# Attention with q and k in three column blocks and a masked block-diagonal k, and another order of the embedding stage's transfers

### Which function is being tuned?

```python
h = concat([patch_embed(x), txt])              # 32 sequences, 16 + 77 = 93 tokens, 192 channels
h = h + attn0(layernorm(h)); h = h + moe0(layernorm(h))
h = h + mixer(layernorm(h)); h = h + block1(layernorm(h))   # block1: norm, attention, norm, MoE

# attn0: 12 heads of 16
global_max_x = jnp.abs(x).max(axis=(0, 1))     # over all 32 sequences
max_weight = jnp.abs(qkv_weight).max(axis=0)
channel_scale = _round_ln_pow2(global_max_x ** ALPHA / max_weight ** (1.0 - ALPHA))
qkv = (x / channel_scale) @ (qkv_weight * channel_scale).T + qkv_bias
out = softmax(q @ k.T * scale) @ v; out = out @ proj_weight.T + proj_bias
```

### Which lines change?

In both attentions the head padding goes: the weight columns become three blocks of 128 for q and k (q of heads 0 to 7; k of heads 0 to 7; then 64 columns of q and 64 of k for heads 8 to 11), and the weights shrink from 960 to 576 columns. A head no longer begins at a multiple of 32 partitions, so k's rows go into kbd 64 rows at a time, four times for each group of heads, each time multiplied by a 0/1 column of a mask that says which rows belong to head j. ScalarE writes the first group, VectorE the other two. In the embedding stage all four text groups are first on SyncE's queue, then the image chunks (moved there from ScalarE's queue), the text rows of H and the weights; ScalarE takes all text groups before the image tokens, and VectorE's order is changed to match.

```diff
+                text(1)
+                sp.dma_start(k.ident[:, :], a["c_ident"]).then_inc(unit_in, 16)
+                text(2)
+                text(3)
+                sp.dma_start(bp[:, :], a["tok_b"]).then_inc(fixed_in, 16)
+                for c in range(KC):
+                    sp.dma_start(emb[:, c, :], a["emb"][:, c, :]).then_inc(chunk_in[c], 16)
                 for q in range(B):
                     for row, p, t, n in rows_of(q * L + NP_, NTXT):
                         sp.dma_start(k.H[p:p + n, t * D:(t + 1) * D], a["txt"][q, row:row + n, :]).then_inc(joined, 16)
-                text(2)
-                text(3)
-                sp.dma_start(*aw.loads[1]).then_inc(weight_in[1], 16)
+                for c in range(2):
+                    sp.dma_start(*aw.loads[c]).then_inc(weight_in[c], 16)
...
-                largest_weight(0, 128)
                 spread_of(1)
                 scale_of(1)
                 largest(0)
                 spread_of(2)
                 scale_of(2)
                 largest(1)
+                spread_of(3)
+                scale_of(3)
+                largest(2)
                 spread_of(IMAGE)
                 scale_of(IMAGE)
-                spread_of(3)
-                scale_of(3)
+                largest(3)
                 spread_of(OWN)
-                largest(2)
-                largest_weight(1, D1)
-                largest(IMAGE)
+                largest_weight(0, 128)
                 scale_of(OWN)
...
-                for c in range(KC):
-                    act.dma_start(emb[:, c, :], a["emb"][:, c, :]).then_inc(chunk_in[c], 16)
...
-                root(0)
-                sizes(0)
-                root(1)
-                sizes(1)
+                for g in TEXT:
+                    root(g)
+                    sizes(g)
                 for m in range(NPT):
                     act.wait_ge(mm, m + 1)
                     act.activation(tok[:, NTT + m, :], k.PS[:, m, 0:D], ACT.Copy).then_inc(ev, 1)
-                root(2)
-                sizes(2)
                 root(IMAGE)
                 sizes(IMAGE)
-                root(3)
-                sizes(3)
                 root(OWN)
...
-    WQK = 2 * NC * 128
+    WQK = 3 * 128
...
                 def keep_k(c):
 
-                    v.wait_ge(s["k_mm"], c + 1)
-                    for j in (2, 3):
-                        r = slice(32 * j, 32 * j + 32)
-                        src = k.PS[r, KB[c], 0:GT].rearrange("p (s l) -> p s l", s=SPG)
-                        ins = v.tensor_copy(kbd[r, c, :, j, :], src)
+                    v.wait_ge(s["k_mm" if c < 2 else "r_mm"], 1)
+                    for j in range(4):
+                        ins = v.tensor_scalar(kbd[ROWS[c], c, :, j, :], keys_of(c), share_of(c, j), None, ALU.mult)
                     ins.then_inc(s["k_ev_v"], 1)
...
-                for c in range(NC):
-                    q_or_k(0, c)
-                    if smooth and c == 1:
-                        pe.wait_ge(s["smoothed"], 4)
-                    q_or_k(1, c)
+                block_of(0)
+                block_of(1)
+                if smooth:
+                    pe.wait_ge(s["smoothed"], 4)
+                block_of(2)
...
-        return np.concatenate([heads32(w[0:D]), heads32(w[D:2 * D]), w[2 * D:3 * D]], axis=0).T
+        return np.concatenate([w[0:128], w[D:D + 128], w[128:D], w[D + 128:2 * D], w[2 * D:3 * D]], axis=0).T
```

### What does the profiler show before the change?

One profiled execution on the slowest core, in us unless ns is written; L12 is line 12 of the kernel. 1 busy time (PEld: TensorE's weight loads), 2 busy tenths in 40 slices (PEclk: granted clock), 3 DMA queues, 4 the chain that ended last, 5 costly groups with the idle time before them and its releaser, 6 DMA issues. The chain is left out here.

```text
span 473.9 us, 8520 instructions; the slowest of 8 cores (469.0 to 473.9 us)
## 1 busy us (share of the span) xinstructions
PE 437.0 (92%) x3107; PEld 331.6 (70%) x3107; DVE 287.0 (61%) x685; ACT 249.0 (53%) x507; POOL 163.2 (34%) x120
## 2 busy tenths in 40 slices
PE   4835999999999999999999999999899989999995
PEld 3724679777777777777766656568867967788884
DVE  1667584575555555555667999969558565445443
ACT  1644455544444444444368966746254547566662
POOL 3000069200552656649303613140039010244440
PEclk9676998799999999999999999999999879999998
DMA  8910794004499998540030300000085000567600
GB/s 178 262 38 1 201 259 93 0 1 114 138 315 295 291 287 279 136 96 0 2 135 0 102 0 1 1 1 1 0 200 151 2 8 1 118 147 167 156 1 26
DMA packets 26254, 49.81 MB, mean 105 GB/s; under 512 B 3747, under 2 KB 18956, under 8 KB 25572
## 3 DMA queue, kind: packets, MB, share of 16 engines
q1 hardware_dynamic: 25074, 46.94, 37.8%
q10 hardware_dynamic: 1138, 2.32, 1.8%
HBM read 48.92 MB, written 0.29 MB: 104 GB/s over the span
## 5 line engine op out<-in xcount | busy, mean ns | idle before, releaser
L1230 DVE TENSOR_TENSOR ex_lo<-PS,ex_hi 128x372 bf16<-128x372 f32 x108 | 58.8, 545 | 70.8 <-ACT ex_hi L1185 70.3
L853 POOL TENSOR_TENSOR ex_ul<-ex_f 128x1536 bf16<-128x1536 f32 (+1 forms) x18 | 39.2, 2177 | 135.3 <-DMA ex_fd<-ex_down_dram 135.3
L1135 PE MATMUL PS<-ex_fd,ex_hi 128*124 128x192 bf16 x324 | 80.5, 249 | 0.9 <-DVE ex_lo L1230 0.9
L1137 PE MATMUL PS<-ex_fd,ex_lo 128*124 128x192 bf16 x324 | 80.0, 247 | 0.0
L1136 PE MATMUL PS<-ex_dl,ex_hi 128*124 128x192 bf16 x324 | 78.9, 244 | 0.0
L1185 ACT ACTIVATE ex_hi<-PS 128x372 bf16<-128x372 f32 x108 | 51.9, 481 | 38.5 <-DVE PS L1216 37.0
L1114 PE MATMUL PS<-ex_xh,ex_f 128*128 128x372 bf16 x168 | 54.4, 324 | 0.9 <-issue 0.8
L1117 PE MATMUL PS<-ex_xr,ex_f 128*128 128x372 bf16 x168 | 54.8, 326 | 0.0
L1118 PE MATMUL PS<-ex_xr,ex_rl 128*128 128x372 bf16 x168 | 54.7, 326 | 0.0
L1116 PE MATMUL PS<-ex_xh,ex_ul 128*128 128x372 bf16 x168 | 54.6, 325 | 0.0
L1115 PE MATMUL PS<-ex_xl,ex_f 128*128 128x372 bf16 x168 | 54.5, 324 | 0.0
(11 more groups left out here) (312 smaller groups left out, 879.2 us busy)
## 6 DMA issues: line engine op xcount, KB each, us to landing
ex_f<-ex_up_dram SPq DMA_DIRECT2D x28, 384.0 KB, 8.5
ex_fd<-ex_down_dram SPq DMA_DIRECT2D x18, 576.0 KB, 10.3
ex_f<-ex_up_dram SPq DMA_DIRECT2D x10, 768.0 KB, 7.3
ex_f<-ex_up_dram SPq DMA_DIRECT2D x16, 192.0 KB, 6.3
mm_wr<-mm_wr_dram SPq DMA_DIRECT2D x1, 2304.0 KB, 15.6
mm_wr<-emb_dram ACTq DMA_DIRECT2D x6, 352.0 KB, 16.4
mm_wi<-mm_wi_dram SPq DMA_DIRECT2D x2, 1024.0 KB, 12.7
mm_wo<-mm_wo_dram SPq DMA_DIRECT2D x1, 1728.0 KB, 15.9
```

What stands on the lines that cost most here:

```text
L853: po.tensor_tensor(self.ul[:, h, :], self.f0[:, h, :], self.high(self.f0, h, every), ALU.subtract)
L1135: pe.matmul(y, hi[:, c % NB, t], dh, start=(c == 0 and j != 1), stop=False)
L1137: ins = pe.matmul(y, lo[:, c % NB, t], dh, start=False, stop=(c == IC - 1 and j != 0))
L1230: v.tensor_tensor(lo[:, c % NB, :], up_bank(n), hi[:, c % NB, :], ALU.subtract).then_inc(lo_ready, 1)
```

### How fast was the old version?

| what | value |
|---|---|
| time, median of 3 runs | 476.13 us |
| profiled execution, own time | 475.69 us |
| its span, slowest core (core 5) | 473.9 us |
| PE / DVE / ACT busy, share of the span | 92% / 61% / 53% |
| granted TensorE clock, mean of core 5 | 0.950 |
| stretch 30 to 40 us: PE / DVE / ACT busy | 0.00 / 8.89 / 6.94 us |
| first attention: two copies of k on DVE | 1.11 us |
| first attention: two copies of k on ACT | 0.96 us |
| first attention's loop, from the scores matmul at 64.50 us to the next at 66.12 us | 1.62 us |
| last of the six image chunks used on PE, from | 25.69 us |

### What was expected?

It took transfers, then VectorE and ScalarE in turn, to bound the embedding stage, and TensorE the stages after the savings. 476.1 - 7.5 (embedding) - 2.9 - 2.8 (attentions) = about 463 us, range 458 to 468.

### Did it help?

The kernel now needs 1.3% more time.

The kernel became slower: 482.01 us, median of 4 runs (481.09 to 483.3), against 476.06 us before (475.79 to 476.27, 4 runs); the ratio is 1.0127, interval 1.0103 to 1.0152. Ratios here leave disturbed runs out; where a kernel's cores ran at different clocks, the text gives them, since the clock is the subject.

What follows compares the result with a forecast made beforehand.

Steps and rivals of the forecast that it cites:

- should reach the end: After the embedding stage and attentions: all savings lie ahead of TensorE-limited stages, so the kernel's end comes at about 463 us.
- the embedding stage end 7.5 us earlier: Embedding stage: text first and waits removed, less some time given back at the tail, ends it about 7.5 us earlier.
- 4.4 + 5.5 - 2: Embedding stage: some 4.4 us from the start, 5.5 us from the waits, about 2 us given back by the tail.
- 2.9 and 2.8 us sooner: First and second attention: first maximum about 8.2 us after the projections' start instead of 11.0, six matmul passes remaining of twelve.
- VectorE's eight masked pieces of k: Each attention: VectorE writes eight masked pieces where it copied six, about 4.4 us, done just after the values.
- The rival: Attention loop: fewer dense matmuls ahead drop the clock to 0.50, adding 19 us, giving 482 us; slower had 3%.

### Why was the prediction wrong?

**The main cause.** In the changed kernel TensorE's granted clock fell to 0.81 of full speed, while or just after it embedded the images, and stayed there for 160 us. The new transfer order packs that stage's matmuls together: on core 5, 20 keep-busy matmuls (matmuls on a constant tile that only keep TensorE at work) from 10.13 us, then all 48 image matmuls without a gap to 22.96 us. The other cores do nearly the same: each counted from its own start, they begin the image matmuls at 13.0 to 14.6 us, with at most 2.2 us of idling between the two blocks. The clock of whole pairs of cores falls at 18 to 22 us, four cores in the profiled execution, and by their mean clocks all eight in the three others. Apart from short stretches at half clock it stays at 0.81 through the first attention and most of the first expert stage, until 181 to 182 us. Between 90 and 180 us the expert matmuls of 372 columns take 365 to 367 ns on core 5, which is held at 0.81, and 320 to 321 ns on core 0, at 1.00. With the changed embedding stage alone, the attentions put back, the kernel took 486.75 us. With the whole change, but the image operands replaced by zeros, it took 463.36 us instead of 482.01: the clock costs 18.7 us, more than the change saves.

The Trainium skill, page "TensorE: Matmul & The Clock Gate", section "Seeing it yourself", describes a peak-current limiter that takes the clock to 13/16 and that all-zero operands do not trip. The measured 0.81 and the run on zeros agree with it. The Trainium skill gives the whole die as the limiter's unit and says that it holds while the load lasts. Here cores 2, 3 and 4, 5 were held while 0, 1 and 6, 7 were free, and it ended at 181 to 182 us with TensorE still fully busy, so there the measurement decides.

**The step that failed.** The prediction said that the savings lie ahead of stages in which TensorE is the limit and "should reach the end". They did reach those stages, but it took for granted that TensorE would run them at the clock of before; it put the price of another clock in them at nothing, and that price was 18.7 us. Before, all eight cores ran the experts at 1.00 (100 to 110 us), and the image matmuls were broken up by waits for chunks, and on core 5 stood at a clock of 0.50 from 12 to 20 us. Timeline of core 5 of before:

```profile
11.27 2.93 PE L277 MATMUL PS<-mm_wr 128*128 128x192 f32 x8 [3.18 <-DMA mm_wr<-emb_dram]
15.60 6.59 PE L277 MATMUL PS<-mm_wr 128*128 128x192 f32 x24 [1.40 <-DMA mm_wr<-emb_dram]
22.72 1.57 PE L277 MATMUL PS<-mm_wr 128*128 128x192 f32 x8 [0.53 <-DMA mm_wr<-emb_dram]
25.69 1.57 PE L277 MATMUL PS<-mm_wr 128*128 128x192 f32 x8 [1.41 <-DMA mm_wr<-emb_dram]
```

**The savings were right.** The prediction had the embedding stage end 7.5 us earlier (its own terms, 4.4 + 5.5 - 2, make 7.9). On core 5 the stage's last maximum came 9.4 us earlier (45.19 to 35.79). The first attention's projections came 7.3 us earlier (49.51 to 42.24): 14 keep-busy matmuls at half clock held TensorE to 38.41 us, and ScalarE stood 1.72 us for TensorE ahead of the attention, where it had stood 1.05 us. The prediction did not count this, so part of the agreement with 7.5 is luck. It had each attention reach its first maximum 2.9 and 2.8 us sooner. On a core at 1.00 the way there from the projections took 8.36 and 8.38 us, where before it took 11.0 in both, so 2.6 us each. The sum with these, 476.1 - 7.3 - 2.6 - 2.6 = 463.6 us, lies 0.2 us from what the run on zeros measured. VectorE's eight masked pieces of k took the 4.41 us that were forecast (4.4).

**The rival named the right number by luck.** The prediction's way to a slower kernel had the clock fall to 0.50 at an attention's loop, for 482 us. In the first attention's loop the four free cores ran at 1.00 and the four held cores at 0.81, a clock that they had had since the embedding stage. The attentions alone, with the embedding stage put back, took about 471 us (ratio 0.9897). The chance of slower, 3%, was far too low: an altered burst of TensorE work at the start was not looked at as a risk.

**What stays open.** Which amount of work sets it off, why pairs of cores go together, and what ends it at 181 to 182 us. No run put the gaps between the chunks back with all else kept, so that it is the packing that counts is argued, not shown. How long a core runs at full clock does not decide it alone: core 2 fell after 5 us, while without the 20 keep-busy matmuls core 5 ran the image matmuls at full clock for some 6 us and did not fall. Taking those 20 away gave 463.93 to 467.08 us in three runs and, with cores 0 and 1 at a mean clock of 0.871, 496.61 in a fourth, so it is not a safe cure.

### What carries over to other kernels?

A change to a short burst of TensorE work on all cores can cost clock far beyond its own stage: look at the granted clock of every core in every stretch, not at the slowest core's page alone. At a kernel's start check the profile's column of the granted clock against the pace of equal matmuls, since it reads 1.00 where the trace has no clock record yet. To tell a clock loss from a change in the schedule, feed the suspected matmuls zeros with everything else in place. Matmuls that only keep TensorE busy can cost more than they give: without 20 of them part of the image matmuls ran at half pace, and the kernel was still some 15 to 18 us shorter in three of four runs (the fourth took 496.61 us).

### What did the runs show that was not expected?

- The clock of 0.81 comes in pairs of neighbouring cores. With the changed embedding stage and the old attentions six, eight, four, four and eight cores were held over five runs (mean clock 0.912 to 0.925), always as pairs 0-1, 2-3, 4-5, 6-7.
- It outlives what set it off by a nearly fixed time. By the clock records it lasts 160.3 to 163.0 us on each of the five pairs held in two traces (the whole change, and the changed embedding stage alone), and equally long on both cores of a pair, to 0.01 us. A stretch at half clock in between does not end it: the clock comes back at 0.81, not at 1.00, after that.
- Full load alone does not bring it: before the change TensorE was busy in 130.00 of the 130 us from 100 to 230 us on core 5, in the expert stage, and the clock was 1.00 on all eight cores. Those are mostly bf16 matmuls, though, and the image matmuls are fp32.
- TensorE starts slow, whatever the column says: in the run without the 20 keep-busy matmuls, the image matmuls of core 5 began at 14.13 us, 320 ns apart, and went to 163 ns at the first clock record, 17.45 us.
- With the attentions alone changed, one program spread over 13 us between cores. One visible difference is the clock after the attention's loop, which some cores lose and some do not. Windows of its core 2 (460.3 us), then of its core 6 (473.5 us):

```profile
80.00:90.00 10.00, 9.25 (x64) 6.48 (x63) 5.77 (x18) 5.76 (x12) 0.00 (x0) 1.00 0.00 0
```

```profile
80.00:90.00 10.00, 6.22 (x32) 4.88 (x32) 3.26 (x20) 2.42 (x4) 6.30 (x3) 0.67 0.00 0
```
